# Layer 1's first pass of a quantised graph block: transposes ahead of the support product, both halves of x's quantisation back to back, and four steps in the body of TensorE's later loops

## What was changed

In chunk 0, TensorE's program puts the transposes of slab s+3 ahead of the support product of slab s+2. VectorE's program runs the clip and the rounding of x's slab s+3 one right behind the other (`quantise_x` is `clip_x` and then `round_x`), ahead of `split_lo` and the clip of the support; before, the rounding stood behind these two. TensorE's loops of chunks 1 to 4 have four steps in a body and three rounds, in place of two steps and six rounds.

```diff
@@ VectorE, slot0
                 if not static or s + 2 < T:
                     copy_turned(*ahead(n, j, 2))
                 if not static or s + 3 < T:
-                    clip_x(*ahead(n, j, 3))
+                    quantise_x(*ahead(n, j, 3))
                 if not static or s + 1 < T:
                     split_lo(0, *ahead(n, j, 1))
                     clip_support(*ahead(n, j, 1))
-                if not static or s + 3 < T:
-                    round_x(*ahead(n, j, 3))
                 if not static or s + 1 < T:
                     round_support(*ahead(n, j, 1))
@@ TensorE, slot0
                 step(0, 4 * n + j, j % 2, last=last)
+                if not static or s + 3 < T:
+                    transpose_x(*ahead(n, j, 3))
                 if not static or s + 2 < T:
                     support_product(*ahead(n, j, 2))
-                if not static or s + 3 < T:
-                    transpose_x(*ahead(n, j, 3))
@@ TensorE, ahead of chunk 0's loop
             step(0, 1, 1, part=(4, CHUNKS[0][1]))
+            transpose_x(1, 0)
             support_product(0, 3)
-            transpose_x(1, 0)
@@ TensorE, chunks 1 to 4
                 step(c, 1, 1)
-                with pe.Fori(1, T // 2 - 1) as m:
-                    for j in range(2):
-                        step(c, 2 * m + j, j)
+                with pe.Fori(0, QT - 1) as n:
+                    for j in range(4):
+                        step(c, 4 * n + j + 2, j % 2)
                 step(c, T - 2, 0)
```

## What the kernel has to compute

```python
h = jnp.maximum(_layernorm(x), 0.0)                     # layer 1
xq  = round(minimum(h / act_alpha, 1) * 15)             # 4 bits
sup = relu(matmul(xq, weight_q) * act_delta * wgt_delta)
sq  = round(minimum(sup / act_alpha2, 1) * 15)
x   = x + matmul(adj, sq) * support_delta
h = jnp.maximum(_layernorm(x), 0.0)                     # layer 2
a = (adj + adj.T) * 0.5 + eye                           # dinv = rowsum(a) ** -0.5
y = Coefficient2 @ (dinv[:, None] * a * dinv[None, :])  # Coefficient2 = adj
x = x + y @ h
```

## The kernel as it stood

| what | value |
|---|---|
| time, median of 3 (lowest to highest) | 485.53 us (485.29 to 485.73) |
| profiled execution's own time | 487.27 us |
| its span in the trace | 485.5 us |
| granted TensorE clock | 1.0 of full speed |
| TensorE (PE) busy | 475.8 us (98%), 2117 matmuls |
| weight loads (PEld) busy | 377.1 us (78%) |
| VectorE (DVE) busy | 348.0 us (72%) |
| ScalarE (ACT) busy | 246.8 us (51%) |
| GpSimd (POOL) busy | 85.9 us (18%) |
| DMA | 110.40 MB, mean 227 GB/s |

### Its profile

One profiled execution on the slowest core, in us unless ns is written; L12 is line 12 of the kernel. 1 busy time (PEld: TensorE's weight loads), 2 busy tenths in 40 slices (PEclk: granted clock), 3 DMA queues, 4 the chain that ended last, 5 costly groups with the idle time before them and its releaser, 6 DMA issues.

```text
span 485.5 us, 6518 instructions
## 1 busy us (share of the span) xinstructions
PE 475.8 (98%) x2117; PEld 377.1 (78%) x2117; DVE 348.0 (72%) x495; ACT 246.8 (51%) x389; POOL 85.9 (18%) x155
## 2 busy tenths in 40 slices
PE   6899999999999999999999999999999999999996
PEld 2467767888788888888888888888887888887885
DVE  6998887457768976665767665449978968747784
ACT  3797786776599555531231231116666333335430
POOL 3645520022510220000000000002600200700300
PEclk9999999999999999999999999999999999999999
DMA  8987568999999465555655666747992897999954
GB/s 269 347 286 276 192 209 244 323 333 269 319 301 327 145 202 203 173 190 208 202 179 178 207 211 190 239 126 173 205 264 68 203 255 258 220 244 324 271 98 167
DMA packets 45687, 110.40 MB, mean 227 GB/s; under 512 B 4192, under 2 KB 6240, under 8 KB 45664
## 3 DMA queue, kind: packets, MB, share of 16 engines
q1 hardware_dynamic: 38848, 97.27, 61.2%
q0 software_dynamic: 6528, 12.58, 14.4%
q10 hardware_dynamic: 288, 0.26, 0.2%
HBM read 105.91 MB, written 4.19 MB: 227 GB/s over the span
## 4 chain that ended last, share of the span: by engine, by line
PE 87%; DMA 7%; DVE 3%; issue 1%; ACT 1%; POOL 0%; SPq 0%; DVEq 0%; ACTq 0%
PE bank L1379 60%; PE bank L1476 23%; DMA stage_t<-in_adj_t 4%; PE bank L1337 3%; DMA stage_a<-in_adj_t 2%; DMA wgt<-in_weight 1%; PE bank L1326 1%; PE bank L1350 1%; DVE w_lo L925 0%; ACT w_hi L636 0%; DVE bn L785 0%; DVE x_sb L909 0%; SPq L309 0%; POOL stage_a L492 0%; DVE x_sb L915 0%
## 5 line engine op out<-in xcount | busy, mean ns | idle before, releaser
L1379 PE MATMUL bank<-moving,w_hi 128*128 (+1 forms) x762 | 257.1, 392 | 0.4 <-issue 0.2
L1379 PE MATMUL bank<-moving,w_lo 128*128 (+1 forms) x506 | 197.4, 390 | 0.0
L1379 PEld LDWEIGHTS bank<-moving,w_hi 128*128 128x128 f32 x762 | 143.0, 188 | 33.1 <-issue 1.5
L851 DVE TENSOR_TENSOR w_lo<-stage_t,w_hi 128x640 fp32r<-128x640 f32 (+2 forms) x78 | 78.5, 1006 | 83.0 <-ACT w_hi L585 82.6
L585 ACT ACTIVATE w_hi<-stage_t 128x640 fp32r<-128x640 f32 (+2 forms) x78 | 68.8, 882 | 126.1 <-PE bank L1379 122.0
L1379 PEld LDWEIGHTS bank<-moving,w_lo 128*128 128x128 f32 x506 | 95.0, 188 | 18.7
L1476 PE MATMUL bank<-w_hi,moving 128*128 128x512 f32 x304 | 93.9, 390 | 0.6 <-DVE w_lo L925 0.6
L1476 PEld LDWEIGHTS bank<-w_hi,moving 128*128 128x128 f32 x304 | 56.8, 188 | 13.4 <-DVE w_lo L925 1.9
L1476 PE MATMUL bank<-w_lo,moving 128*128 128x512 f32 x152 | 59.1, 389 | 0.0
L1476 PE MATMUL bank<-third_hi,moving 128*128 128x512 f32 x144 | 44.3, 389 | 0.0
L492 POOL DMA_DIRECT2D stage_a<-in_adj_t x8 | 9.9, 1240 | 180.3 <-DMA stage_a<-in_adj_t 156.5
(11 more groups left out here) (128 smaller groups left out, 456.8 us busy)
## 6 DMA issues: line engine op xcount, KB each, us to landing
stage_t<-in_adj_t SPq DMA_DIRECT2D x38, 512.0 KB, 3.9
stage_a<-in_adj SPq DMA_DIRECT2D x30, 512.0 KB, 4.9
stage_a<-in_adj_t SPq DMA_DIRECT2D x28, 512.0 KB, 8.5
stage_t<-in_adj_t SPq DMA_DIRECT2D x32, 320.0 KB, 5.1
stage_a<-in_adj SPq DMA_DIRECT2D x16, 448.0 KB, 5.8
stage_t<-in_adj_t SPq DMA_DIRECT2D x16, 384.0 KB, 5.6
stage_a<-in_adj SPq DMA_DIRECT2D x16, 384.0 KB, 5.2
stage_t<-in_adj_t POOLq DMA_DIRECT2D x12, 512.0 KB, 12.8
```

The lines of the kernel that those rows point to most:

```text
L851: nc.vector.tensor_tensor(w_lo[:, j % 2, first:cols], from_transpose(c, n, j)[:, first:cols], w_hi[:, j % 2, first:cols].bitcast(F32), ALU ...
L1379: mm = nc.tensor.matmul(bank[:, t % BANKS, :], w[:, i * P:(i + 1) * P], mov, start=(first and m == 0), stop=(last and m == len(passes) - 1))
```

## Measured

Change in run time: +0.40%.

The changed kernel takes 487.64 us (median of 15 runs) against 485.74 us (15 runs of the kernel before beside them): 1.9 us slower, a ratio of 1.0040 with a 95% interval of 1.0033 to 1.0048. (The ratios in this document are those on record; they differ from the quotient of the two medians by up to 0.12%.) The profiled execution took 487.93 us, its span is 486.1 us.

The account below looks back on a forecast made before the run. The prediction took TensorE to bound the kernel wherever the change acts. It summed 485.53 - 0.5 (weight load) - 0.25 (rounding of x) to about 484.8 us, range 484.0 to 485.8.

Parts of the forecast that it names:

- only what shortens TensorE's own sequence, or a wait in it, can move the end: Wherever the change acts: TensorE bounds the kernel, a first-pass round being 3.92 us, all on TensorE.
- a gain of 0.25 us: First pass, VectorE: rounding x fills its 0.41 us wait for w_hi; at most 0.56 us, less for direct dependence: -0.25 us.
- The late steps: First pass: at most four later steps estimated at 2.96 us where others take 2.82, 0.14 us more each, 0.56 us.
- the strongest way to a slower kernel: First pass: VectorE's two dependent pairs set the pace, 0.15 us more in twelve rounds, 487.3 us; slower by over 0.2%: 0.09.
- the longer bodies give nothing: Layer 2's loops: TensorE is busy for 180.00 of 180.00 us, so no back edge shows and longer loop bodies gain nothing.
- The gain that was counted: First pass, TensorE: weights load behind a support matmul, hiding 0.08 us a round, about 1.0 us over twelve; half counted, -0.5 us.

## Review

### Why the prediction was wrong

The prediction was a gain of 0.7 us, to 484.8 us; measured was a loss of 1.9 us (487.64 against 485.74 us). By the traces the first pass takes 1.1 us longer and the last product, which the change doesn't touch, 1.0 us. The main cause in the first pass is that VectorE's round became longer than TensorE's: with VectorE's dependent pairs pulled apart the whole change took 486.12 us. The cause in the last product is the place at which a piece of TensorE's program is loaded: with that place moved the whole change took 486.62 us.

**First cause: VectorE became the pace of the first pass.** The prediction held that only what shortens TensorE's own sequence, or a wait in it, can move the end, and counted the rounding of x right behind its clip as a gain of 0.25 us, since it would fill VectorE's wait for `w_hi` (the high part of a slab, which ScalarE rounds). That step failed. When a rounding follows its own clip it needs the clip's output: from clip to rounding is 0.58 us for x and 0.64 us for the support, where the instruction behind a clip came 0.40 and 0.39 us later while it was other work. Both pairs stand back to back now, 0.18 + 0.25 = 0.43 us a round more. VectorE's round, 3.63 us at its shortest before (copy to copy, 47.92 to 51.55 us), is 4.06 us with no wait for another engine, over TensorE's 3.92 before and 3.84 now. With VectorE's order changed alone the kernel took 486.44 us against 485.41, 1.0 us slower. With other instructions put between the halves of both pairs the whole change took 486.12 us against 485.41, 0.7 us over the kernel before in place of 1.9, and from 34 us on every round of the first pass was TensorE's 3.84 us. The late steps that the rounding was meant to shorten (2.96 us in place of 2.82) stayed: four of the five steps that start between 51 and 68 us take 2.97 to 3.01 us in the changed kernel. They are not in every execution either: in the trace of the long loop bodies alone, whose first pass is that of the kernel before, every step from 31 us on takes 2.82 us.

The prediction had named VectorE's pace as the strongest way to a slower kernel, with 0.15 us a round and 487.3 us, and gave a slower kernel 9 chances in 100. The size of the round was right (4.06 - 3.92 = 0.14 us); that 487.3 comes near the measured 487.64 us is luck, since half of the loss arose in the last product. It should have summed VectorE's round as it had summed TensorE's: the trace of before had VectorE busy for 31.96 of 36.00 us between 30 and 66 us.

The Trainium skill's page "VectorE: DVE Perf Modes", section "The DRAIN you can't avoid", says of a chain of copies that a semaphore after each costs nothing extra over one at the end. It does not say whether one copy reads another's output, and no run here takes a semaphore away. What this case's traces show is that the instruction that needs the output of the one before it starts later: 0.58 and 0.64 us against 0.40 and 0.39.

**Second cause: the longer program moved a load of TensorE's code to where a critical transfer lands.** The prediction said that the longer bodies give nothing, because TensorE is busy for 180.00 of 180.00 us in layer 2's loops. That reading of the loops was right (they run no faster and no slower), and as a verdict on the time it was wrong, because it looked only where the loop runs. With four-step bodies alone the kernel took 486.85 us against 485.41. TensorE's code comes in pieces of 16 KB, 0.88 to 1.73 us each on the DMA queues, and longer bodies shift all later pieces against the work. In the three kernels with long bodies and the old tail one piece passes at 437 to 440 us, while the third of four reloaded pairs is landing on busy queues (from 436 to 441 us the DMA engines are busy for 90% or more of most slices of the profile, and never for under 70%); the last sixteenth of that pair comes 0.75 to 0.95 us behind the fifteenth, and TensorE stands for 1.3 to 1.5 us between two matmul starts. In the seven traces with the piece elsewhere that lag is at most 0.49 us and the longest distance of two starts there 0.63. With the bodies still long and the piece moved by some written-out steps, the kernel took 485.52 us against 485.46: the loss was gone. In the whole changed kernel the same move brought 487.64 down to 486.62 us. So the runs show that the layout of TensorE's program costs, and not the bodies. That the piece of code is what holds the last sixteenth is an inference from its place in ten traces: a last part of the fourth pair came 0.81 to 1.06 us late in four traces with no such piece near.

The Trainium skill's page "DMA: Bandwidth & Descriptors", section "Issuing engines are not separate DMA queues", says that transfers of different issuers run on the same 16 DMA engines and interleave. The trace agrees for data: between 436 and 441 us the packets of two queues take 55.1 and 52.0% of the time of 16 engines, more than all of it. That a piece of code shares one of these engines with the late part is an inference; the trace names no engine for a packet.

**The gain that was counted.** The prediction took half of 0.08 us a round, 0.5 us, for the weight load that the new order hides; the other half was to come back in front of the transposes and the support product. The size was right, and in an undisturbed round all of it comes: 3.84 us for 3.92, with 0.24 + 0.86 us for transposes and support product as 0.22 + 0.88 before. That it is the weight load stays an inference: the prediction read it off the step's first matmul, which started 0.31 us ahead of the second where others are 0.23 us apart, and in the changed kernel's undisturbed round that distance is 0.41 us (35.36 to 35.77 us) though the round is shorter. None of it reaches the end. First, the prediction had no term for what the new place of the transposes asks: ahead of the loop one of them now waits 0.7 to 0.8 us for the rounded x, in all four traces with the transposes ahead. From the second part of step 1 to the start of step 3 TensorE takes 6.8 to 6.9 us there and 6.3 to 6.5 us in the other six traces. That is 0.5 us, about half of the changed kernel's 1.1 us in the first pass. Second, most later rounds are no shorter: with the transposes ahead alone, where the kernel took 485.81 us against 485.41, they are 3.95 to 4.12 us, held by VectorE and ScalarE (2.7 us of waits of `w_lo` for `w_hi`, 8 times, and 2.6 us in the kernel before). Only where VectorE was relieved as well did all later rounds take 3.84 us.

**How the causes add up.** In the traces the first pass (from the first matmul behind the second support product to the first behind the last) takes 55.5 to 56.0 us in the five kernels that leave it alone, 55.8 on average, and 56.9 in the changed one, with the piece of code moved too. With VectorE's order alone it takes 56.9, with the transposes ahead alone 56.5, with the pairs filled 55.3 us. The last product takes 154.2 us in the changed kernel and 153.2 on average in the seven without the late pair. That is 1.1 and 1.0 us, of 1.9 measured. One trace of a last product is not sharp, though: that of the kernel before takes 153.8 us, with another wait of 0.6 us, as much as two of the three with the late pair (153.8 and 153.9). By time alone the split is as near: 1.2 us of loss left when the piece of code is moved (486.62 against 485.46), and 0.7 to 1.0 us for the piece. The losses of the three parts alone, 1.0, 0.4 and 1.4 us, are more than the whole change's 1.9 and do not simply add. The start of the traces (first work to the second support product) scatters by 1.0 us from one execution to the next, whatever the kernel, and is in no sum.

What stays open: how much of the relief with separated pairs comes from the filled gaps and how much from the statistics that moved forward with them; what the 0.7 us are that the kernel with separated pairs still loses, since its trace shows 0.6 us less in the first pass and 0.6 us more in the last product; and why, with four-step bodies in layer 2 alone, the last part is 0.49 us late while the code comes at 452 us only.

### What to carry to other kernels

Add up the round of every engine of a pipelined pass, with start-to-start distances and not busy times, before calling one of them the limit: an engine at 3.6 us beside one at 3.9 has room for 0.3 us, and two instructions that depend on each other back to back use it up. Put independent work between the halves of such a pair. When a change asks for a result earlier, look for the first place where it isn't ready, ahead of the loop too. When a change makes a program longer, look in the DMA rows for the loads of code, and in the late stages for a transfer that they now meet; here four written-out steps moved such a loss away, and nothing says that it stays away after the next edit.

### What the runs showed of the hardware that was not expected

In the three traces in which a load of 16 KB of code (0.94 us) passed while a 512 KB transfer was landing on busy queues, the last sixteenth of that transfer came 0.75 to 0.95 us late and TensorE waited 0.9 to 1.1 us for it. A rounding that reads its own clip's output started 0.58 to 0.64 us behind the clip's start, against 0.39 to 0.40 us for work that doesn't. Six rounds of a loop or three made no difference that could be seen: the loops take 253.6 to 254.8 us in all traces, with long bodies or short.
